# Rows of B and C spread over the partitions by DMA through DRAM, a second mask bank, and a residual kept in DRAM

## What was changed

B and C rows are copied in float32 to `rest` (32 partitions), stored to DRAM once a chunk, and loaded again, for each tick, as one DMA that writes the B row and the C row of a state into all 128 partitions of one of four slots of `rows_b`. The splitting into bfloat16 parts and the two matmuls a tick are gone. One of the two banks that become free is a second mask bank, so that a mask matmul waits for the weighing before the last; the hidden rows have 12 slots in place of 16. The residual copy `xm` becomes a store to DRAM and a load into `x3`.

```diff
-HBANKS, HSLOTS, NST = 2, 16, 4
+HBANKS, HSLOTS, NST = 2, 12, 4
+GS, CSLOTS, CPARTS = 1, 4, 2
...
+    for g in range(TICKS_N // GS):
+        tick = GS * (g - 1)
+        put(tick % TICKS_N, "M" if g else "F", "rows_in", g)
+    put(0, "F", "load_x")
+    put(0, "B", "residual_in")
+    put(10, "M", "residual_out")
+    put(TICKS_N - 1, "B", "store")
...
-                put_half(half, st, "expert_mask", *pair, wh)
+                put_half(max(half - 1, 2 * tick + 3), st, "expert_mask", *pair, wh)
...
-        late[t].append(("M", "spread", *step))
...
+        rows_b = sb("rows_b", [128, CSLOTS, GS * CPARTS * WIDE])
+        rows_d = nc.dram_tensor("rows_d", (NCH, S * CPARTS * WIDE), F32, kind="Internal").ap()
+        residual_d = nc.dram_tensor("residual_d", (TILE, JJ * WH * C), F32, kind="Internal").ap()
...
+            def rows_out(body, a, k):
+
+                n = cols(k)[-1]
+                sp.wait_ge(*nth("rows_copied", a, k + 1))
+                dst = rows_d[k, 0:S * CPARTS * n].rearrange("(s p n) -> p s n", p=CPARTS, n=n)
+                for p in range(CPARTS):
+                    r = S * (2 - CPARTS + p)
+                    sp.dma_start(dst[p], rest[r:r + S, :n]).then_inc(sems["rows_stored"], 16)
+
+            def rows_in(body, a, g):
+
+                k, s = divmod(g * GS, S)
+                m = GS * CPARTS * cols(k)[-1]
+                if s == 0:
+                    sp.wait_ge(*nth("rows_stored", a, 16 * CPARTS * (k + 1)))
+                else:
+                    ahead = 1 if s + GS == S else 0
+                    sp.wait_ge(*nth("g_done", a, GS * (g + ahead - CSLOTS + 1)))
+                src = rows_d[k:k + 1, s // GS * m:(s // GS + 1) * m].broadcast_to([128, m])
+                sp.dma_start(rows_b[:, g % CSLOTS, 0:m], src).then_inc(sems[f"rows_loaded{g % CSLOTS}"], 16)
...
+                TT(rows(xh["b"]), rows(xh["b"]), each(stat["r"][:, 2, :]), ALU.mult).then_inc(sems["r_scaled"], 1)
                 pool.wait_ge(*nth("r_scaled", a))
-                pool.wait_ge(*nth("kept", a))
-                TT(flat(x3), flat(x3), flat(xm), ALU.add).then_inc(sems["residual_added"], 1)
+                pool.wait_ge(*nth("residual_back", a, 16))
+                TT(flat(x3), flat(x3), flat(xh["b"]), ALU.add).then_inc(sems["residual_added"], 1)
...
-                dve.tensor_tensor(hid[:, slot, :n], hid[:, slot, :n], pW[:, :n], ALU.mult).then_inc(sems["weighed"], 1)
+                dve.tensor_tensor(hid[:, slot, :n], hid[:, slot, :n], pW[wh][:, :n], ALU.mult).then_inc(sems["weighed"], 1)
...
-                dve.wait_ge(*nth("C_ready", a, t + 1))
-                dve.tensor_tensor(state[:, t % NST, :n], state[:, t % NST, :n], pC[:, :n],
+                dve.wait_ge(*nth(f"rows_loaded{t // GS % CSLOTS}", a, 16 * (t // (GS * CSLOTS) + 1)))
+                r = (CPARTS * (t % GS + 1) - 1) * n
+                dve.tensor_tensor(state[:, t % NST, :n], state[:, t % NST, :n], rows_b[:, t // GS % CSLOTS, r:r + n],
                                   ALU.mult).then_inc(sems["g_done"], 1)
...
-                dve.wait_ge(*nth("B_ready", a, t + 1))
-                dve.tensor_tensor(st, dtx[:, k % 2, :n], pB[:, :n], ALU.mult).then_inc(sems["dBu_done"], 1)
+                dve.wait_ge(*nth(f"rows_loaded{t // GS % CSLOTS}", a, 16 * (t // (GS * CSLOTS) + 1)))
+                r = CPARTS * (t % GS) * n
+                dve.tensor_tensor(st, dtx[:, k % 2, :n], rows_b[:, t // GS % CSLOTS, r:r + n],
+                                  ALU.mult).then_inc(sems["dBu_done"], 1)
...
-                pe.wait_ge(*upto("weighed", WH * body.nth("unit", t, j, e) + wh))
+                pe.wait_ge(*upto("weighed", WH * body.nth("unit", t, j, e) + wh - 1))
```

More of the change, by code:

```diff
@@ L90, in ticks @@
         put(p + 7, st, "pre_proj", k)
-        put(p + 8, st, "pre_split", k)
-        put(p + 9, st, "pre_mid", k)
-        put(p + 10, st, "pre_parts", k)
+        put(p + 8, st, "rows_out", k)
         for f in range(len(FACTORS)):
@@ L114, in ticks @@
     put(8, "B", "rms2")
-    put(14, "M", "keep")
     norm("b", "B", 15, 17, 19, 21, 23)
@@ L275, in build @@
         pick = sb("pick", [128, WH * E, C], BF16)
-        pickm = sb("pickm", [128, 2 * S], BF16)
         wc = [sb(f"wc{n}", [128, D]) for n in range(2)]
         wz = sb("wz", [128, D])
-        wx = sb("wx", [128, 128])
+        wx = sb("wx", [128, 2 * S])
         wdt = sb("wdt", [128, D])
@@ L296, in build @@
         x12 = sb("x12", [TILE, JJ, WH, C])
-        xm = sb("xm", [TILE, JJ, WH, C])
         x3 = sb("x3", [TILE, JJ, WH, C])
@@ L328, in build @@
         factors = [lo, *fac]
-        rest = sb("rest", [128, WIDE])
+        rest = sb("rest", [2 * S, WIDE])
         obf = {t: b[0:PROWS, 0:WH * C].rearrange("p (a c) -> p a c", a=WH) for t, b in (("f", ex), ("b", dt))}
-        bc = sb("bc", [128, 2, WIDE], BF16)
-        pB, pC = pb("pB"), pb("pC")
+        rows_b = sb("rows_b", [128, CSLOTS, GS * CPARTS * WIDE])
+        rows_d = nc.dram_tensor("rows_d", (NCH, S * CPARTS * WIDE), F32, kind="Internal").ap()
+        residual_d = nc.dram_tensor("residual_d", (TILE, JJ * WH * C), F32, kind="Internal").ap()
+        pB = pb("pB")
         pH = [pb(f"pH{n}") for n in range(HBANKS)]
-        pW, pY = pb("pW"), pb("pY")
+        pW, pY = [pb(f"pW{n}") for n in range(WH)], pb("pY")
         pM = [pb(f"pM{n}") for n in range(2)]
@@ L342, in build @@
             sem(f"x_loaded{n}", 16)
-            sem(f"stored{n}", 16)
+        sem("stored", 16 * JP * WH)
         for t in "ctmb":
@@ L348, in build @@
             sem(f"r_{n}")
-        for n in ("residual_added", "residual_ready", "kept", "xh_added"):
+        for n in ("residual_added", "residual_ready", "xh_added"):
             sem(n)
+        sem("kept", 16)
+        sem("residual_back", 16)
+        sem("rows_copied", NCH)
+        sem("rows_stored", 16 * CPARTS * NCH)
+        for n in range(CSLOTS):
+            sem(f"rows_loaded{n}", 16 * TICKS_N // (GS * CSLOTS))
         for n in ("cstack_act", "cstack_dve", "mstack_act", "mstack_dve"):
@@ L361, in build @@
             sem(f"y_added_{t}", NG)
-        for n in ("x_exp", "z_exp", "x_log", "z_log", "x_sig", "z_sig", "xc_done", "z_done", "bc_hi", "bc_rest", "bc_mid", "bc_done",
+        for n in ("x_exp", "z_exp", "x_log", "z_log", "x_sig", "z_sig", "xc_done", "z_done",
                   "dt_abs", "dt_relu", "dt_exp", "dt_done",
@@ L365, in build @@
             sem(n, NCH)
-        for n in ("B_ready", "C_ready", "dBu_done", "scan_done", "g_done", "decay_done"):
+        for n in ("dBu_done", "scan_done", "g_done", "decay_done"):
             sem(n, TICKS_N)
@@ L464, in _ @@
                 load(state[:, 1, C:2 * C], W_in[D:2 * D])
-                for r in (0, 64, 96):
-                    load(state[r:r + 2 * S, 2, 0:D], W_xproj[R:R + 2 * S])
+                load(state[0:2 * S, 2, 0:D], W_xproj[R:R + 2 * S])
                 load(ysum[0:C, 0, 0:D], W_out)
@@ L477, in tokens @@
                 return a[image].rearrange("h (wh jj jp) c -> jp wh h jj c", wh=WH, jp=JP)[jp, wh]
[L479 to L487, removed]
-                if "B" in body.stages:
[L489 to L494, removed]
@@ L496, in _, with load_x, store @@
-            iterations(sp, part)
-            for n in range(JP * WH):
-                sp.wait_ge(*nth(f"stored{n}", IMAGES - 1, 16))
+            def load_x(body, a):
+                sp.wait_ge(*nth("x1_done", a - 1, NG))
+                for n in range(JP * WH):
+                    jp, wh = divmod(n, WH)
+                    sp.dma_start(xin[jp * H:jp * H + H, :, wh, :], tokens(x, a, jp, wh)).then_inc(sems[f"x_loaded{n}"], 16)
+            def store(body, a):
+                sp.wait_ge(*nth("y_added_b", a, NG))
+                for n in range(JP * WH):
+                    jp, wh = divmod(n, WH)
+                    sp.dma_start(tokens(out, a, jp, wh), x3[jp * H:jp * H + H, :, wh, :]).then_inc(sems["stored"], 16)
@@ new lines, in residual_in, with residual_out @@
+            def residual_in(body, a):
+                sp.wait_ge(*nth("stored", a - 1, 16 * JP * WH))
+                sp.dma_start(flat(x3), residual_d).then_inc(sems["residual_back"], 16)
+            def residual_out(body, a):
+                if "B" in body.stages:
+                    sp.wait_ge(*nth("residual_added", a - 1))
+                else:
+                    sp.wait_ge(*nth("residual_ready", a))
+                sp.dma_start(residual_d, flat(x12)).then_inc(sems["kept"], 16)
+            def rows_out(body, a, k):
[5 more added lines that the diff above has]
+                    sp.dma_start(dst[p], rest[r:r + S, :n]).then_inc(sems["rows_stored"], 16)
@@ L501, in _ @@
+            parts = dict(load_x=load_x, store=store, residual_in=residual_in, residual_out=residual_out,
+                         rows_out=rows_out, rows_in=rows_in)
+            iterations(sp, lambda body: run_jobs(body, parts))
+            sp.wait_ge(*nth("stored", IMAGES - 1, 16 * JP * WH))
```

(52 more changed lines are left out.)

## What the kernel has to compute

```python
x = x + conv3x3(ln(x)) + bias
t = x + moe_f(ln(x))                 # 8 experts of 64 -> 128 -> 64, top 2
# Mamba: D = 128 channels, S = 16 states
xc, z = split(xr @ W_in.T); xc = silu(causal_conv4(xc))
dt_in, Bm, Cm = split(xc @ W_xproj.T)
dt = softplus(dt_in @ W_dt.T + b_dt)
h[d, s] = exp(dt * A[d, s]) * h[d, s] + dt * xc * Bm[s]
y[d] = sum_s h[d, s] * Cm[s]
out = rms_norm(((y + xc * D_skip) * silu(z)) @ W_out.T)
x = ln(t) + out + t
x = x + moe_b(ln(x))                 # 8 experts of 64 -> 64 -> 64, top 2
```

## Baseline

| | |
|---|---|
| median of 3 runs | 15,875.32 us (15,868.07 to 15,885.06) |
| profiled execution | 15,868.98 us, span 15,867.2 us |
| VectorE (DVE) busy | 13,029.2 us, 82% |
| TensorE (PE) busy | 10,196.6 us, 64% |
| GpSimd (POOL) busy | 8,824.1 us, 56% |
| ScalarE (ACT) busy | 8,220.3 us, 52% |
| chain that ended last | PE 36%, DVE 33%, issue 16%, ACT 5%, POOL 3% |

### Profiler output for the unedited kernel

The page is one execution under the profiler, slowest core; times in us unless marked ns, Lnnn a source line. Parts: engine busy times, 40 slices in busy tenths (PEclk is TensorE's granted clock), DMA queues, the critical chain, the costliest instruction groups (busy, mean ns, idle before and its releaser), DMA issues.

```text
span 15867.2 us, 174657 instructions
## 1 busy us (share of the span) xinstructions
PE 10196.6 (64%) x37575; PEld 3906.5 (25%) x37575; DVE 13029.2 (82%) x20284; ACT 8220.3 (52%) x15156; POOL 8824.1 (56%) x5792
## 2 busy tenths in 40 slices
PE   5666666666666666666666666666666666666665
PEld 1222222222222222222222222222222222222222
DVE  4888888888888888888888888888888888888886
ACT  3555545555455555555554555545555555555453
POOL 2655555555565555555555655556555555555564
PEclk7777777777777777777777777777777777777776
DMA  0000000000000000000000000000000000000000
GB/s 10 1 1 5 5 5 5 5 1 5 5 5 5 1 5 5 5 5 2 4 5 5 5 5 1 5 5 5 5 1 5 5 5 5 1 5 5 5 3 5
DMA packets 216621, 66.61 MB, mean 4 GB/s; under 512 B 214160, under 2 KB 215360, under 8 KB 215360
## 3 DMA queue, kind: packets, MB, share of 16 engines
q1 hardware_dynamic: 215360, 52.98, 1.8%
HBM read 27.27 MB, written 25.69 MB: 3 GB/s over the span
## 4 chain that ended last, share of the span: by engine, by line
PE 36%; DVE 33%; issue 16%; ACT 5%; POOL 3%; DVEq 1%; ACTq 0%; POOLq 0%; SPq 0%; DMA 0%
DVE state L1079 8%; PE pH L1217 7%; PE pY L1249 7%; DVE state L1074 6%; DVE hid L1017 4%; PE pC L1293 3%; PE pB L1293 3%; PE pM L1284 3%; PE pY L1171 2%; ACT hid L724 2%; PE pW L1231 2%; DVE state L1059 2%; PE pM L1190 2%; POOL ysum L599 1%; DVE ysum L1089 1%
## 5 line engine op out<-in xcount | busy, mean ns | idle before, releaser
L599 POOL TENSOR_TENSOR ysum<-ysum,state 128x448 f32<-128x448 f32 (+1 forms) x3584 | 5363.1, 1496 | 4728.3 <-DVE state L1059 4698.4
L1079 DVE TENSOR_TENSOR_SCAN state<-dA,state 128x448 f32<-128x448 f32 (+1 forms) x4096 | 4707.6, 1149 | 3.4
L1074 DVE TENSOR_TENSOR state<-dtx,pB 128x448 f32<-128x448 f32 (+1 forms) x4096 | 2268.5, 554 | 1014.7 <-PE pB L1293 987.8
L1017 DVE TENSOR_TENSOR hid<-hid,pW 128x448 f32<-128x448 f32 (+1 forms) x3072 | 1693.7, 551 | 1393.2 <-PE pW L1231 759.7
L796 ACT ACTIVATE dA<-dt,A 128x440 f32<-128x440 f32 (+1 forms) x4096 | 2155.3, 604 | 1009.5 <-POOL dt L580 1007.3
L1293 PE MATMUL pB<-bc,pickm 128*128 128x448 bf16 (+1 forms) x4096 | 1662.6, 406 | 1509.7 <-DVE state L1074 1349.9
L1059 DVE TENSOR_TENSOR state<-state,pC 128x448 f32<-128x448 f32 (+1 forms) x4096 | 2270.3, 554 | 1.2
L724 ACT ACTIVATE hid<-pH,hbias_f 128x336 f32<-128x336 f32 (+1 forms) x2048 | 1089.1, 583 | 1453.4 <-PE pH L1217 1448.9
L1293 PE MATMUL pC<-bc,pickm 128*128 128x448 bf16 (+1 forms) x4096 | 1673.6, 409 | 144.4 <-DVE state L1059 100.6
L1231 PE MATMUL pW<-wT_f,pick 128*128 128x336 bf16 (+1 forms) x2048 | 780.8, 381 | 930.3 <-DVE hid L1017 871.1
L1217 PE MATMUL pH<-dual_f,win_f 64*128 64x448 f32 (+1 forms) x4096 | 1156.5, 647 | 210.0 <-ACT hid L724 208.9
(11 more groups left out here) (201 smaller groups left out, 16296.7 us busy)
## 6 DMA issues: line engine op xcount, KB each, us to landing
xin<-in_x_dram SPq DMA_DIRECT2D x128, 196.0 KB
out_dram<-x SPq DMA_DIRECT2D x128, 196.0 KB
win_f<-in_L_ffn_W_dram SPq DMA_DIRECT2D x2, 256.0 KB
win_b<-in_L_ffn_w_dram SPq DMA_DIRECT2D x2, 128.0 KB
wout_f<-in_L_ffn_W_dram SPq DMA_DIRECT2D x1, 256.0 KB
cw<-in_L_conv_kernel_dram SPq DMA_DIRECT2D x3, 48.0 KB
wout_b<-in_L_ffn_w_dram SPq DMA_DIRECT2D x2, 64.0 KB
ex<-in_L_ffn_b_dram SPq DMA_DIRECT2D x6, 2.0 KB
```

The source lines that it names most:

```text
L599: TT(ysum[:, k % 2, :n], before, state[:, t % NST, :n], ALU.add).then_inc(sems["acc_done"], 1)
L1017: dve.tensor_tensor(hid[:, slot, :n], hid[:, slot, :n], pW[:, :n], ALU.mult).then_inc(sems["weighed"], 1)
L1074: dve.tensor_tensor(st, dtx[:, k % 2, :n], pB[:, :n], ALU.mult).then_inc(sems["dBu_done"], 1)
L1079: dve.tensor_tensor_scan(out=st, data0=dA[:, s, :n], data1=st, initial=0.0, op0=ALU.mult, op1=ALU.add).then_inc(sems["scan_done"], 1)
```

## Forecast, written ahead of the run

The prediction took VectorE, the busiest engine, taking turns with GpSimd, as the bound: 11,060 (steps) + 1,640 (VectorE's other work) + 1,900 (GpSimd's not hidden) + 350 (waits) = 14,950 us, range 14,400 to 15,700.

## On the chip

Slower: a run takes 4.6% more time than it did.

The changed kernel takes 16,601.64 us (median of 4 runs, 16,596.01 to 16,611.26) against 15,871.69 us for the kernel before: a ratio of 1.0459, 95% interval 1.0441 to 1.0477. It is slower by 4.6%.

What follows compares the result with a forecast made beforehand.

Steps and rivals of the forecast that it cites:

- the turns: Scan steps: VectorE and GpSimd alternate on operand pairs in SBUF; 2.7 us a step in the mean, 11,060 us for 4,096.
- 1,900 us for GpSimd's other instructions: GpSimd's work besides its adds in the scan steps: 1,900 of 3,050 us counted as not hidden.
- the weighings at nothing: Expert weighings, 1,694 us on VectorE: they read PSUM and should hide under GpSimd's adds, so add no time.
- VectorE's other work: VectorE outside scan steps and weighings: 2,090 us less 450 of splitting, entered as 1,640 us.
- the 2,400 us ahead of the B product and the weighing: VectorE's idle time, 1,015 and 1,393 us, mostly for TensorE's spread rows and masks: most should go.
- 350 us of waits: VectorE's idle time assumed to remain after the change, entered in the sum as 350 us.
- The loads: DMA loads of B and C rows: 1.64 GB at 186 GB/s need 8.8 ms, below the span.
- three steps of lead: Row loads issued three steps ahead, which should cover their time.
- the other side: Slower outcome: turns hold up every product and weighings do not hide, adding 1,694 us, near 16,640 us; slower 0.14.

## Looking back

### Why the prediction was wrong

- **The main cause of the slower kernel: both products take turns with GpSimd.** Once B and C lie in SBUF, each product reads a pair in SBUF, and such an instruction waits until a running GpSimd instruction ends. The two products took 2,409 us more (554 to 870 and 826 ns in the mean), though the shortest of them are as short as before (591 against 586 ns for the B product of 448 columns). With both products reading a PSUM bank that is filled once, and all the loads kept, they took 550 and 552 ns and the kernel 15,204 us, 1,398 us less than the changed kernel. With their operand moved into SBUF in the kernel before, and its hidden slots cut to 12 as in the changed kernel, they took 763 and 798 ns and that kernel went from 15,869 to 17,141 us.
- The Trainium skill, page "SBUF — State Buffer", section "SBUF: two separate sides", calls the port pair that GpSimd shares with VectorE an exclusive lock, which an instruction with two SBUF inputs needs against a GpSimd instruction that reads SBUF, and which is held for a whole instruction. The trace agrees: a C product of 0.50 us lasted 3.49 us, to 0.36 us beyond the end of the GpSimd instruction in whose course it had started.
- **Foreseen, and of about the right size.** The forecast took the turns from a scan that was held behind a GpSimd instruction. It put two products and a scan, with a wait for GpSimd's add, at 2.7 us a step, added 1,900 us for GpSimd's other instructions, and counted the weighings at nothing, as hidden in these waits. That makes 12,960 us for products, scans and weighings; they took 13,065 (11,416 and 1,650). VectorE's other work was put at 1,640 us and took 1,595. No row stood behind the 1,900, so it is partly luck that the sum came out so near. One weighing of 0.59 us lies whole within an add of 1.30 us; in the whole trace GpSimd was at work during 65% of the weighings' time, not much above its 56% of the span, so how far they hid is not shown by that.
- **The step that failed: the idle time.** The forecast said that most of the 2,400 us ahead of the B product and the weighing should go, and left 350 us of waits in the sum. The profile after has 1,937 us, and that error of 1,587 us is almost all of the 1,652 us between 14,950 and 16,602. The profile before already spoke against the term: of its 2,838 us of idle time 430 stood at other places, so all of the 2,400 and some of these had to go. With the busy time as measured, 350 us of idle time would make some 15,010 us. That is arithmetic which no run shows, and the two do not move apart: with both products on a PSUM bank VectorE's busy time fell by 1,877 us and its idle time rose by 492.
- **Why the waits stayed.** I took the releaser's name, TensorE, for the broadcast matmuls and the single bank. In the kernel before, VectorE stood 1,315 us ahead of weighings for TensorE; in these gaps TensorE ran the experts' own float32 matmuls for 475 us, masks for 333 and broadcasts of B and C for only 81. Of the 988 us ahead of the B product for TensorE, the broadcasts were 192. After the change 953 us still stood ahead of the weighings, 942 of them for TensorE: masks had fallen to 149 us, but the experts' matmuls had risen to 579. Another 320 us stood ahead of the B product, and waits that had been small grew (the logits 14 to 105 us, the input image's first reduction 1 to 121 us). Even with both products on a PSUM bank the idle time was 2,429 us, only some 400 below that of the kernel before. With the second mask bank undone the kernel took 16,882 us, so the bank was worth 281 us and not the 1,393 that it stood next to.
- **The loads** cost little, as forecast. 1.76 GB moved in 34.7% of the DMA engines' span, 5.8 ms, where the forecast had 8.8. With each load cut to 64 columns, one seventh of the bytes, the kernel took 16,591 us, the same within the intervals. That three steps of lead should cover the loads was not quite so: 157 us of idle time ahead of the B product ended with the landing of a load.
- **The chances and the range.** The forecast named the other side by its price: turns at every product, with the weighings not hidden, near 16,640 us. That the measured time lies next to it is luck: products, scans and weighings together took what the forecast had for hidden weighings, and the difference was idle time. The range ended at 15,700 us because I gave no bad case to the 350 us.

### What to carry to other kernels

Taking an operand out of PSUM was not free for VectorE here, where GpSimd is 56% busy: a product with two operands in SBUF waited behind whole GpSimd instructions (3.49 us in place of 0.50 for 336 columns), one with an operand in PSUM didn't (0.61 us for 448 columns, in the course of one). So look at what the existing pairs in SBUF (here the scan) suffer, and charge it to the new ones. Idle time listed behind an engine is a wait for that engine's whole order: before counting it as a gain, look at what that engine ran in the gap. Check a sum by its parts: busy and idle time of the bounding engine apart, and the idle time that is to remain against what stands today at places that the change is not meant to help (here 350 us against 430).

### What the runs showed of the hardware

- Turns with GpSimd move from one instruction to another: with both products reading a PSUM bank, the products took 2,434 us less, but the scan took 1,198 ns in the mean instead of 1,091, 438 us more, and VectorE's busy time fell by 1,877 us.
- 4,096 loads that each fill 128 partitions from one DRAM row (336 or 448 KB) landed in 3.4 and 3.7 us in the median, and their bytes made no difference to VectorE's products: 877 and 822 ns with a seventh of the bytes, 870 and 826 with all.
- TensorE's granted clock, a mean over stretches at its two levels (1.2 and 2.4 GHz), was 0.747 before and 0.676 after, with 8,192 matmuls fewer (busy 10,197 to 8,285 us); the experts' first float32 matmuls went from 647 to 654 ns, and the kernel with both products on a PSUM bank was faster than the kernel before at 0.681.
